# Norms folded into weights, x turned by the host layout, router folded into the output projection, base sum on GpSimd

### What does this kernel compute?

```python
def layernorm(x, eps=1e-5): return (x - mean(x)) / sqrt(var(x) + eps)
def rmsnorm(x, w): return w * x * rsqrt(mean(x * x) + 1e-6)

# x: (4, 1024, 256), ctx: (4, 154, 256)
# cross attention: 16 heads of 16, softmax over the 154 context rows
x = x + attend(layernorm(x) @ Wq.T + bq, ctx @ Wk.T + bk, ctx @ Wv.T + bv) @ Wo.T + bo
def ffn(y0):                      # y0 = layernorm(x), and its result is added to x
    h = rmsnorm(y0, ln1_w)
    q, k, v = h @ Wq + bq, h @ Wk + bk, h @ Wv + bv       # 16 query heads, 4 key/value heads of 16
    q, k = rmsnorm(rope(q), qn_w), rmsnorm(rope(k), kn_w)
    out = causal_attention(q, k, v)
    out = out * sigmoid(out @ Wg + bg)
    x2 = y0 + out @ Wo + bo
    h2 = rmsnorm(x2, ln2_w)
    e = argmax(h2 @ Wr + br)                              # one of 8 experts
    u = h2 @ W1[e] + b1[e]
    return x2 + (u[:512] * sigmoid(u[512:])) @ W2[e] + b2[e]
return x + ffn(layernorm(x))
```

### What does the change do?

The host now also gives x turned, tile by tile, so the query projection takes it directly, with weights whose column mean is taken off once at the start; the division by the deviation moves to where its result is read. In the same way x1, unnormalised, is turned and multiplied with q, k, v weights that hold ln1_w and are centred, and the row's scale is applied where PSUM is read. The router's weights ride along as eight columns more of the q, k, v projection and, multiplied with Wo, of the output projection; h2 is no longer turned. y0 and the base sum are formed on GpSimd. The x steps go from 19 to 17 and the tail steps from 8 to 6; the distances between tiles (5 slots) and batches (47) are kept. Three setup steps form the folded weights.

```diff
-TAIL_STEPS, X_STEPS, CTX_STEPS = 8, 19, 6
+TAIL_STEPS, X_STEPS, CTX_STEPS, SETUP_STEPS = 6, 17, 6, 3
 TAIL_EVERY = 4
 X_EVERY, X_BATCH = 5, 47
 
-X_AT = (0, 2, 3, 4, 6, 7, 8, 9, 10, 11, 12, 13, 14, 15, 16, 17, 18, 19, 21)
+X_AT = (0, 1, 2, 4, 5, 6, 7, 8, 9, 10, 11, 12, 13, 14, 15, 16, 18)
+CTX_LEAD, SETUP_AT = 2, 9
 N_QS = 3
-TAIL_AT = (0, 1, 2, 3, 4, 6, 7, 8)
+TAIL_AT = (0, 1, 2, 3, 4, 6)
...
+            def load_xT(X):
+                sp.dma_start(x_T[X % 2].rearrange("p (k n) -> p k n", k=2), a["xT"][X].rearrange("(k p) n -> p k n", p=P)).then_inc(s_xT[X % 2], 16)
...
-            def add_bias(of, b, k, bias, used, n, done):
-                pool.wait_ge(ev(used), n)
-                pool.tensor_tensor(row(b, k, of), row(b, k, of), bias, ALU.add).then_inc(ev(done), 1)
...
                 if kind == "x" and r == 0:
-                    root("mv0", X + 1, rstd[0][:], mv[0][:, 1:2], EPS_LN, "rstd0")
-                if kind == "x" and r == 2:
-
-                    add_bias(xb, b, k, xbias[:, 3], "xn", X + 1, "x_biased")
-                if kind == "x" and r == 16:
-                    add_bias(y0, b, k, b_o[:], "hh", X + 1, "y0_biased")
-                if kind == "x" and r == 13:
-                    root("mv1", X + 1, rstd[1][:], mv[1][:, 1:2], EPS_LN, "rstd1")
-                if kind == "x" and r == 14:
-                    root("y0_ss", X + 1, rs_row[:], ss[:], EPS_RMS, "y0_rs")
-                if kind == "x" and r == 17:
+                    root("mv0", X + 1, rstd[:], mv[0][:, 1:2], EPS_LN, "rstd")
+
+                    pool.tensor_tensor(row(b, k, xb), row(b, k, xb), xbias[:, 3], ALU.add).then_inc(ev("x_biased"), 1)
+                if kind == "x" and r == 12:
+
+                    pool.wait_ge(ev("mv1"), X + 1)
+                    pool.tensor_scalar(squares[:, 0:1], mv[1][:, 1:2], EPS_LN, None, ALU.add)
+                    pool.tensor_scalar(squares[:, 1:2], mv[1][:, 1:2], 1.0 + EPS_RMS, EPS_LN * EPS_RMS, ALU.mult, ALU.add).then_inc(ev("squares"), 1)
+                    pool.wait_ge(ev("squares"), X + 1)
+                    if X >= 2:
+                        _, rd, _, after = turns[M].at("qkv", (X - 2) % ST, (X - 2) // ST)
+                        pool.wait_ge(rd, after)
+                    pool.tensor_tensor(roots[X % 2][:], squares[:], minus_half[:, 0:2], ALU.pow).then_inc(ev("roots"), 1)
+                    pool.wait_ge(ev("roots"), X + 1)
+
+                    y = row(b, k, y0)
+                    pool.tensor_scalar(y, row(b, k, xb), mv[1][:, 0:1], roots[X % 2][:, 0:1], ALU.subtract, ALU.mult).then_inc(ev("y0"), 1)
+                    pool.tensor_scalar(ratio[:], roots[X % 2][:, 1:2], roots[X % 2][:, 0:1], squares[:, 1:2], ALU.mult, ALU.mult).then_inc(ev("ratio"), 1)
+                    pool.wait_ge(ev("y0"), X + 1)
+                    pool.tensor_tensor(y, y, b_o[:], ALU.add).then_inc(ev("y0_biased"), 1)
+                if kind == "x" and r == 15:
                     root("h_ms", X + 1, h_rs[:], hs[:], EPS_RMS, "h_rs")
+                    pool.wait_ge(ev("ratio"), X + 1)
+                    pool.tensor_scalar(row(b, k, yr_all), qkv[:, QK:QKR], ratio[:], None, ALU.mult).then_inc(ev("yr"), 1)
+                    pool.wait_ge(ev("yr"), X + 1)
+                    pool.tensor_tensor(row(b, k, yr_all), row(b, k, yr_all), r_const[:], ALU.add).then_inc(ev("yr_const"), 1)
                 if kind == "tail" and r == 4:
+
+                    pool.wait_ge(ev("x2"), X + 1)
+                    pool.wait_ge(s_st, 32 * X + 32)
+                    pool.tensor_tensor(base[:], x2, row(b, k, xb), ALU.add).then_inc(ev("base"), 1)
                     root("x2_ss", X + 1, s_rs[:], s_ss[:], EPS_RMS, "x2_rs")
...
-                    dst = take(M, "xnT", *at)
-                    pe.wait_ge(ev("xn"), X + 1)
-                    turn_blocks(dst, xn, 2).then_inc(ev("xnT_ps"), 1)
-                if r == 2:
                     dst = take(M, "q", *at)
-                    await_read(M, "xnT", *at)
-                    project(dst[:, 0:D], xnT, xw[:, 0]).then_inc(ev("q_ps"), 1)
-                if r in (4, 5, 6):
-
-                    if r == 4:
+                    pe.wait_ge(s_xT[X % 2], 16 * (X // 2 + 1))
+                    if X == 0:
+                        pe.wait_ge(ev("wq_centred"), 1)
+                    project(dst[:, 0:D], x_T[X % 2], xw[:, 0]).then_inc(ev("q_ps"), 1)
...
-                if r == 15:
-                    dst = take(M, "hT", *at)
-                    pe.wait_ge(ev("hh"), X + 1)
-                    turn_blocks(dst, hh, 2).then_inc(ev("hT_ps"), 1)
-                if r == 16:
+                if r == 13:
+                    dst = take(M, "x1T", *at)
+                    pe.wait_ge(ev("x1"), X + 1)
+                    turn_blocks(dst, row(b, k, xb), 2).then_inc(ev("x1T_ps"), 1)
+                if r == 14:
                     if X == 0:
-                        pe.wait_ge(s_w, NW * 16)
+                        pe.wait_ge(ev("set_up"), 1)
                     dst = take(M, "qkv", *at)
-                    await_read(M, "hT", *at)
-                    project(dst[:, 0:QKV], hT, w_qkv[:]).then_inc(ev("qkv_ps"), 1)
+                    await_read(M, "x1T", *at)
+                    project(dst[:, 0:ALL], x1T, w_qkv[:]).then_inc(ev("qkv_ps"), 1)
...
-                        project(dst[:, 0:D], gt, w_o[:]).then_inc(ev("wo_ps"), 1)
-                    if r == 5:
-                        dst = take(M, "h2T", *at)
-                        pe.wait_ge(ev("h2"), Y + 1)
-                        turn_blocks(dst, h2, 2).then_inc(ev("h2T_ps"), 1)
-                    if r == 6:
-                        dst = take(M, "logit", *at)
-                        await_read(M, "h2T", *at)
-                        project(dst[:, 0:NE], h2T, w_r[:]).then_inc(ev("logit_ps"), 1)
+                        project(dst[:, 0:DR], gt, w_o[:]).then_inc(ev("wo_ps"), 1)
+            def setup_step(r):
+                if r == 1:
+                    pe.wait_ge(ev("scaled"), 1)
+                    for k in range(2):
+                        pe.matmul(ps_o[:, 0:ALL], ones[:], w_qkv[:, k], start=(k == 0), stop=(k == 1), skip_group_check=True)
+                    for c in range(2):
+                        for k in range(2):
+                            pe.matmul(ps_o[:, ALL + c * NE:ALL + c * NE + NE], wo_T[:, k, c * P:(c + 1) * P], w_qkv[:, k, QK:QKR],
+                                      start=(k == 0), stop=(k == 1), skip_group_check=True)
+                    for k in range(2):
+                        mm = pe.matmul(ps_o[:, ALL + 2 * NE:ALL + 3 * NE], b_o_wide[:, k], w_qkv[:, k, QK:QKR],
+                                       start=(k == 0), stop=(k == 1), skip_group_check=True)
+                    mm.then_inc(ev("sums"), 1)
...
-                    if r == 1:
-                        read(("xnT", *at), "xnT_ps", X + 1, xnT, 2 * P)
...
-                    if r == 14:
-                        act.wait_ge(ev("y0"), X + 1)
-                        act.activation(sqa[:], row(b, k, y0), ACT.Square, scale=D ** -0.5, accum_out=ss[:]).then_inc(ev("y0_ss"), 1)
-                    if r == 15:
-                        read(("hT", *at), "hT_ps", X + 1, hT, 2 * P)
+                    if r == 13:
+                        read(("x1T", *at), "x1T_ps", X + 1, x1T, 2 * P)
...
-                        read(("h2T", *at), "h2T_ps", Y + 1, h2T, 2 * P)
...
-                if r == 1:
-                    dve.wait_ge(ev("rstd0"), X + 1)
-                    ts(xn[:], row(b, k, xb), mv[0][:, 0:1], rstd[0][:], ALU.subtract, ALU.mult).then_inc(ev("xn"), 1)
-                if r == 3:
+                if r == 2:
                     i, rd, _, after = turns[M].at("q", *at)
+                    dve.wait_ge(ev("rstd"), X + 1)
                     dve.wait_ge(ev("q_ps"), X + 1)
-                    read_own(rd, after, tt(qf[:], ps_m[i][:, 0:D], xbias[:, 0], ALU.add))
...
-                if r == 13:
+                if r == 12:
                     i, rd, _, after = turns[M].at("xo", *at)
                     dve.wait_ge(ev("xo_ps"), X + 1)
                     x1 = row(b, k, xb)
                     dve.wait_ge(ev("x_biased"), X + 1)
                     read_own(rd, after, tt(x1, x1, ps_m[i][:, 0:D], ALU.add))
+                    dve.sem_inc(ev("x1"), 1)
+                    if X > 0:
+                        dve.wait_ge(ev("y0"), X)
                     statistics(own, 1, x1)
-                if r == 14:
-                    dve.wait_ge(ev("rstd1"), X + 1)
-                    ts(row(b, k, y0), row(b, k, xb), mv[1][:, 0:1], rstd[1][:], ALU.subtract, ALU.mult).then_inc(ev("y0"), 1)
+                n = QK
                 if r == 15:
-                    if X == 0:
-                        dve.wait_ge(s_w, NW * 16)
-                    dve.wait_ge(ev("y0_rs"), X + 1)
-                    stt(hh[:], row(b, k, y0), rs_row[:], ln1[:], ALU.mult, ALU.mult).then_inc(ev("hh"), 1)
-                n = NH2 * HD
-                if r == 17:
```

(128 more changed lines are left out.)

74 lines of the change are left out of this document (36 added, 38 removed), and 3 rows, old and new, of the table RANK.

### What did one profiled run look like?

The page is one execution under the profiler, slowest core; times in us unless marked ns, Lnnn a source line. Parts: engine busy times, 40 slices in busy tenths (PEclk is TensorE's granted clock), DMA queues, the critical chain, the costliest instruction groups (busy, mean ns, idle before and its releaser), DMA issues. The chain is left out here.

```text
span 1240.2 us, 21228 instructions
## 1 busy us (share of the span) xinstructions
PE 1031.9 (83%) x6994; PEld 572.8 (46%) x6995; DVE 802.4 (65%) x2121; ACT 557.9 (45%) x849; POOL 469.6 (38%) x626
## 2 busy tenths in 40 slices
PE   2667878898688888977899898788898389999996
PEld 2544444344454434444454444444332246666663
DVE  4688787857977795787858758778641634444442
ACT  0224445665445566634455665344676032222220
POOL 3145444324543351354433334344420024434432
PEclk9688999999888999997889999888999589999999
DMA  6223321322223122223221213442124722222220
GB/s 193 48 43 78 73 60 36 77 48 52 64 64 72 42 56 69 52 47 62 60 47 35 60 26 69 122 130 52 35 56 178 279 60 63 68 72 63 68 72 30
DMA packets 185269, 89.39 MB, mean 72 GB/s; under 512 B 157472, under 2 KB 178208, under 8 KB 185152
## 3 DMA queue, kind: packets, MB, share of 16 engines
q1 hardware_dynamic: 177952, 63.49, 21.4%
q0 software_dynamic: 4992, 15.34, 4.1%
q10 hardware_dynamic: 2240, 9.44, 2.0%
HBM read 36.73 MB, written 13.76 MB: 41 GB/s over the span
## 5 line engine op out<-in xcount | busy, mean ns | idle before, releaser
L873 ACT ACTIVATE E<-ps_u 128x1024 f32<-128x1024 f32 (+1 forms) x384 | 368.7, 989 | 263.6 <-PE ps_u L727 180.6
L741 PE MATMUL ps_o<-E,Va 128*32 128x512 f32 x1152 | 175.2, 628 | 7.5 <-POOL E L534 6.9
L814 PE MATMUL ps_u<-W,E 128*128 x312 | 143.2, 602 | 0.6 <-DVE E L1225 0.6
L608 PE MATMUL ps_m<-b 128*128 128x256 f32 (+1 forms) x384 | 127.6, 459 | 9.2 <-DVE mx L1042 5.3
L727 PE MATMUL ps_u<-W 97*128 97x512 bf16 x396 | 123.4, 402 | 10.3 <-ACT E L873 10.2
L505 POOL TENSOR_TENSOR h_rs<-safe_h_rs,minus_half 128x20 f32<-128x20 f32 x32 | 118.1, 3690 | 2.7
L1042 DVE TENSOR_REDUCE mx<-ps_m 128x3 f32<-128x462 f32 x192 | 102.9, 578 | 16.5 <-PE ps_m L655 15.0
L859 ACT ACTIVATE b<-ps_m 128x256 f32<-128x256 f32 (+1 forms) x128 | 54.5, 436 | 121.3 <-PE ps_m L603 95.6
L534 POOL TENSOR_SCALAR_AFFINE_SELECT E<-E 128x1024 f32<-128x1024 f32 x64 | 76.1, 1202 | 63.3 <-ACT E L873 63.3
L859 ACT ACTIVATE ps_u<-b 128x1024 f32 x39 | 40.0, 1028 | 122.7 <-DVE E L1236 96.1
L608 PEld LDWEIGHTS ps_m<-b 128*128 128x128 f32 x384 | 73.3, 205 | 36.1 <-issue 7.3
(11 more groups left out here) (182 smaller groups left out, 1768.7 us busy)
## 6 DMA issues: line engine op xcount, KB each, us to landing
b<-in_b ACTq DMA_DIRECT2D x8, 640.0 KB, 8.3
W<-in_x SPq DMA_DIRECT2D x32, 128.0 KB, 2.4
token_rows<-base SPq DMA_DIRECT2D x32, 128.0 KB, 1.7
token_rows<-h SPq DMA_DIRECT2D x32, 128.0 KB, 1.7
W<-in_L_ffn_W ACTq DMA_DIRECT2D x4, 1024.0 KB, 8.9
W<-in_L_ffn_W SPq DMA_DIRECT2D x4, 1024.0 KB, 8.5
W<-in_L_ffn_W SPq DMA_DIRECT2D x8, 512.0 KB, 8.7
b<-in_xw SPq DMA_DIRECT2D x4, 256.0 KB, 4.5
```

The source lines that it names most:

```text
L608: mm = pe.matmul(dst, xT_[:, k * P:(k + 1) * P], w[:, k], start=(k == 0), stop=(k == 1), skip_group_check=True)
L741: mm = pe.matmul(ps_o[32 * g:32 * g + 32, :], Va[b % 2][:, i, g], E[e][:, (g % 2) * 512:(g % 2) * 512 + 512], start=(r == FIRST[n]), stop= ...
L814: mm = pe.matmul(dst, xT[i][:, k * P:(k + 1) * P], w, start=False, stop=(k == 1), skip_group_check=True)
L873: act.activation(E[e][:, 0:width], ps_u[i][:, 0:width], ACT.Exp).then_inc(rd, 1)
```

### How long did it take before?

| What | Before |
|---|---|
| Median of the timed runs | 1238.59 us |
| The profiled execution's own time | 1241.97 us |
| Its span | 1240.2 us |
| Mean granted TensorE clock | 0.922 |
| Busy: TensorE, VectorE, ScalarE, GpSimd | 1031.9, 802.4, 557.9, 469.6 us |

### What did the forecast say?

The prediction took TensorE, 84% busy in the attention phase, as the nearest thing to a bound. It summed 1238.6 - 46 (removed TensorE work) - about 8 to 1185 us, range 1155 to 1215.

### Did it help?

The edit cost 4.8% of the run time.

The changed kernel took 1299.73 us (median of 4 runs, 1297.26 to 1302.32) against 1238.7 us for the kernel before on the same chip. The ratio is 1.048, with a 95% interval of 1.0438 to 1.0522: 4.8% slower, where 1185 us had been forecast.

The account below looks back on a forecast made before the run.

Parts of the forecast that it names:

- TensorE is the nearest thing to a bound, and 46 us of its work come out whole.: Attention phase: TensorE, 84% busy, is nearest to a bound; removed transposes and router product, 1.45 us per tile, save 46 us.
- The idle time in front of the removed groups goes, if no other wait takes its place.: TensorE's idle before the h2 and router groups, 19 us over 32 tiles, goes; a few of these were counted.
- The change of the schedule cancels against the setup, or gives a small gain.: Folded weights cost a few us at the start; pairs enter three slots earlier, end two sooner: cancelling, to a small gain.
- GpSimd gets about 1.5 us more per tile, off the path unless it delays the mask.: Attention phase: GpSimd, 41% busy, takes 0.73 us per moved pass, about 1.5 us more per tile, normally off the path.
- the way to the other side: GpSimd's in-order queue holds back the mask; each of 32 tiles loses about 1.8 us, giving about 1250 us; slower 0.05.
- VectorE's relief helps TensorE.: Attention phase: VectorE, 76 to 78% busy, loses passes and a 1.5 us wait, letting TensorE's 46 us come out whole.

### Why was the prediction wrong?

The main cause of the loss is that the change moved the steps of the fixed slots against each other. It took two of nineteen x steps out of each tile and kept five slots between tiles, so the others moved against each other, and every engine runs all steps of a slot in one sorted order. With x steps 13 to 16 put one slot later, beside their old neighbours, the kernel fell from 4.8% to 2.5% above the kernel before (1276.3 us); with x step 0 and the first bias pass also back in their old places, to 0.5% (1253.4 us); with the y0 pass and the base sum on VectorE as well, to 0.5% below it (1239.6 us against 1246.6). So, taken in this order, about 4.3 of the 5.3 points are the order of steps and one is GpSimd's extra passes (taken first, these are 1.6). The other side shows it too: the kernel before, with nothing changed but four x steps (and the pairs behind them) moved four slots on, to the neighbours that the change gives them, took 1330.6 us, 6.9% more, of which some 20 us are the later start of the pairs.

The two halves came back in different ways. The first 23 us, for x steps 13 to 16, were shorter waits in the main: TensorE's idle time in the attention phase fell from 218 to 203 us, while its clock was at half for even longer (255 and not 217 us). Of the next 23 us, for x step 0 and the bias pass and with them the order of GpSimd's queue, only 7 were idle time; 17 were the same matmuls running faster, as the mean clock rose from 0.88 to 0.90.

Point by point:

- *TensorE is the nearest thing to a bound, and 46 us of its work come out whole.* This step failed. In the changed kernel TensorE's time outside work rose from 171 to 218 us, and its busy time rose by 10 us. With x steps 0 and 13 to 16 back beside their old neighbours and the y0 and base passes back on VectorE, TensorE is busy for 26 us less than before the change, and yet the kernel is only 0.5% faster: the idle time took up nearly all of it (171 to 194 us). A busy share of 84% wasn't a bound; most of the pace is set by chains from one engine to another within a slot. With the removed work put back, unread, in the version with x steps 13 to 16 restored, the time stayed the same (1275.5 against 1276.3 us), but as the clock rose with it (0.88 to 0.90) this alone wouldn't prove the point. The 46 us were also too much: they add up rows that overlap. By an estimate from the start and end of every matmul of the trace, TensorE's busy time without h2's transposes and the router's product would be 20 us less in the attention phase, where their rows add up to 34 us. The Trainium skill's page "Perfetto Trace Analysis", section "Identifying the Most-Contended Engine", warns that TensorE's busy share isn't a good measure of how close a kernel is to its roofline, because matmuls are pipelined. By that warning 84% says little about the limit; the trace agrees in so far as the rows of the removed matmuls overlapped their neighbours.
- *The idle time in front of the removed groups goes, if no other wait takes its place.* Others did. TensorE's transposes waited 61.0 us for VectorE's cross attention result (L1088), where before they waited 0.7 us, as the rope step, some 3.2 us, now stood ahead of it in the slot. With the slots put back this wait was 0.2 us.
- *The change of the schedule cancels against the setup, or gives a small gain.* This was the costly error: it counted slots and didn't look at which steps share one. The start was mis-sized too. The number of slots fell, and the first causal mask still started at 103.6 us, not 92.9, and at 97.1 us with everything put back; how much of this is the new setup wasn't measured.
- *GpSimd gets about 1.5 us more per tile, off the path unless it delays the mask.* The size was wrong: GpSimd's busy time in the attention phase rose from 376 to 455 us, 2.5 us per tile, as the y0 pass took 1.41 us and not 0.73. The delayed mask was named as the way to the other side, with 1250 us from a loss of 1.8 us per tile that no row shows. In the changed kernel it isn't what happened: TensorE waited 5.3 us in total for the mask, and 6.9 us before. It showed only when x steps 13 to 16 were put back: 17.1 us in total, 3.58 us in one slot of each of the first three batches, where the mask stood behind four small passes and a bias. Restoring that order gave 2.0 points, and taking y0 and base off GpSimd 1.6 points alone or 1.0 on top of it; alone it hardly shortened the wait for the mask. In the slots of the changed kernel itself the second gave nothing (1299.5 us).
- *VectorE's relief helps TensorE.* VectorE did become lighter, 649 us busy up to 1017 us where it had 684 up to 960, and this bought nothing while its passes came in the wrong order.
- *The clock* wasn't in the sum, and the saving was priced as if it would stay as it was. TensorE's clock was at half for 217 us where it had been for 154. It isn't what made the changed kernel slower than the version with x steps 13 to 16 restored, which was at half for longer. But it carried most of what GpSimd's order and passes cost on top of that. With the two worst waits of the changed kernel filled by unread transposes the mean clock was back at 0.92 and the kernel took 1312.5 us, no less than the 1299.7 us without them; the fill made TensorE busy for 46 us more, and only 27 us of that was idle time before.

What stays open: the three corrections were measured on top of one another, and what each alone gives in the slots of the changed kernel isn't known but for the passes; and why the version with all three is no more than 0.5% faster with 26 us less TensorE busy time (763.6 us up to 958 us, against 789.4 up to 960) wasn't taken apart further: the time that it isn't busy rose by 24 us, and which chains hold it there is open. Open is also why the clock holds better without the y0 and base passes on GpSimd, where TensorE's waits are as long.

### What carries over to other kernels?

In a kernel whose engines follow one fixed list, taking a step out also moves all others: list for each slot, before and after, which long pass now stands ahead of a short one that another engine waits for, and price that before the saved work. A busy share is no proof of a bound; add the work twice or put it back unread, see whether the time moves, and read the granted clock beside it, since the added work can lift it. A clock that falls after longer stops can cost more than the stops. Re-tune the slots together with the change, since the same edit was worth nothing in one set of slots and 1.6% in another.

### What did the runs show that was not expected?

- One slot between the causal pairs and the x steps, with nothing else changed, made 39 us (1338.8 against 1299.7 us).
- VectorE's pass L1011 on `rest` took 850 ns on the mean of 26, against 426 ns for the same pass before. In the time line one of them ran 1.23 us beside a mask of GpSimd. Over the whole trace, the 16 that ran beside a mask took 1.19 to 1.23 us and the other 16 took 0.42 to 0.43 us. It isn't the moved passes that slow it: with y0 and base back on VectorE it still took 835 ns, and with the slots put back 425 ns. The Trainium skill's page "SBUF — State Buffer", section "Who interferes with whom", says that VectorE and GpSimd share one pair of ports under an exclusive lock. By that rule, the trace agrees for the mask; three of these passes that began while GpSimd's y0 pass still had 0.38 us to run took 0.43 us and weren't held up, so there the trace differs from it. Which passes meet is again a matter of slots, and how much of the loss goes this way wasn't measured.
- In the version with x steps 13 to 16 restored, a stop of 3.58 us was followed by 7 us at half clock, and the eight matmuls behind it took 2.71 us; with the order of GpSimd's queue restored the stop was 1.82 us, the clock stayed full and the same eight took 2.00 us. Over the phase such stretches add up to more than the stops: 17 us of TensorE's busy time against 7 us of its idle time.
